# Token layer of an audio tower: from two interleaved sequences in a loop to four, written out turn by turn

### Which function is being tuned?

```python
_, top_idx = jax.lax.top_k(q_norm, k_top)            # k_top = 102
q = q * mask[..., None]
scores = jnp.einsum('bhld,bhmd->bhlm', q, k) * scale
probs = jax.nn.softmax(scores, axis=-1)
attn = jnp.einsum('bhlm,bhmd->bhld', probs, v)
attn_out = attn @ o_w + o_b
h1 = _layernorm(x + attn_out, ln1_g, ln1_b)
ff = jax.nn.relu(h1 @ f1_w + f1_b) @ f2_w + f2_b
h2 = _layernorm(h1 + ff, ln2_g, ln2_b)
fused = h2 + attn_out
y = conv1d(fused, conv_w, width 3) + conv_b
y = max over pairs of tokens of relu(y)
```

### Which lines change?

Four sequences are in work in one turn: `n` (keys, values and queries prepared), `b` (scores, probabilities, sums of values), `o` (division, placement, output projection, first layer norm, first feed-forward matmul) and `f` (second feed-forward matmul, second norm, convolution, pooling). The parts of the four are interleaved in each engine's order, and the 34 turns are written out with no loop. PSUM is divided anew: four banks for scores (and for the first feed-forward matmul), one for turned probabilities, one mixed, and two for keys, values and sums. The scores of four heads are now issued back to back, twice in a turn, each still with all 128 contraction rows. The arithmetic of every part stays as it was; `statistics` is now followed by its aggregation in the same function.

```diff
-def turns(eng, turn):
-
-    turn((0, 0), None)
-    turn((1, 0), (0, 0))
-    with eng.Fori(0, PAIRS - 1) as p:
-        turn((0, p + 1), (1, p))
-        turn((1, p + 1), (0, p + 1))
-    turn(None, (1, PAIRS - 1))
-
...
+        score_bank = [ps(f"score{j}") for j in range(4)]
+        turned_bank = ps("turned")
+        mixed_bank = ps("mixed")
+        sums_bank = [ps(f"sums{u}") for u in range(2)]
...
+        HEADS = (0, 2, 4, 6, 1, 3, 5, 7)
+        HALF_HEADS = H0 // 2
+
+        def seq(i):
+            return i if 0 <= i < B else None
+
+        def all_turns(turn):
+
+            for i in range(-1, B + 2):
+                turn(seq(i + 1), seq(i), seq(i - 1), seq(i - 2))
...
+                def turn(n, b, o, f):
+                    following = None if b is None else seq(b + 2)
+                    if following is not None:
+                        take_columns(following)
+                        gather(following, range(4))
+                    if f is not None:
+                        inverse_root(2 * f + 1)
+                        gain_shift_2(f)
+                    if following is not None:
+                        gather(following, range(4, 6))
+                    if b is not None:
+                        shift_x(b)
+                    if following is not None:
+                        gather(following, range(6, H0))
+                    if o is not None:
+                        inverse_root(2 * o)
+                        gain_shift_1(o)
+                        shift_h1(o)
+
+                for i in range(2):
+                    take_columns(i)
+                    gather(i, range(H0))
...
+                def score(i, half):
+                    u = i % 2
+                    if half == 0:
+                        pe.wait_ge(q_diag_ready, i + 1)
+                        pe.wait_ge(kT_ready, i + 1)
+                        if i >= 2:
+                            pe.wait_ge(ff_act, 2 * (i - 1))
+                            pe.wait_ge(ff_dve, 2 * (i - 1))
+                    else:
+                        pe.wait_ge(probs_ready, H0 * i + HALF_HEADS)
+                    for j in range(HALF_HEADS):
+                        nc.tensor.matmul(score_bank[j][0:TOP, :], q_diag[u][:, HEADS[HALF_HEADS * half + j], :], kT[u][:, :],
+                                         start=True, stop=True).then_inc(scores_done[j], 1)
+
...
+                def turn_h1(i):
+                    pe.wait_ge(h1_ready, i + 1)
+                    pe.wait_ge(ao_ready, i + 1)
+                    pe.wait_ge(v_ready, min(i + 3, B))
+                    transpose(sums_bank[i % 2], h1[i % 2]).then_inc(h1_turned, 1)
...
+                def turn(n, b, o, f):
+                    if b is not None:
+                        score(b, 0)
+                    if f is not None:
+                        down(f)
+                    if b is not None:
+                        turn_probs(b, 0)
+                    if n is not None:
+                        project_keys(n)
+                    if b is not None:
+                        sum_values(b, 0)
+                        turn_probs(b, 1)
+                    if o is not None:
+                        place_outputs(o)
+                    if b is not None:
+                        sum_values(b, 1)
+                        score(b, 1)
+                        turn_probs(b, 2)
+                    if o is not None:
+                        turn_attention(o)
+                    if b is not None:
+                        mean_value(b)
+                        sum_values(b, 2)
+                        turn_probs(b, 3)
+                    if o is not None:
+                        project_out(o)
+                    if b is not None:
+                        sum_values(b, 3)
+                        turn_probs(b, 4)
+                    if f is not None:
+                        turn_fused(f)
+                    if n is not None:
+                        project_values(n)
+                    if b is not None:
+                        sum_values(b, 4)
+                        turn_probs(b, 5)
+                    if f is not None:
+                        convolve(f)
+                    if b is not None:
+                        sum_values(b, 5)
+                        turn_probs(b, 6)
+                    if o is not None:
+                        turn_h1(o)
+                    if n is not None:
+                        turn_queries(n, b, f)
+                    if b is not None:
+                        sum_values(b, 6)
+                    if o is not None:
+                        up(o, (0, 1))
+                    if b is not None:
+                        turn_probs(b, 7)
+                    if o is not None:
+                        up(o, (2, 3))
+                    if f is not None:
+                        turn_pooled(f)
+                    if b is not None:
+                        sum_values(b, 7)
...
+                def turn(n, b, o, f):
+                    if b is not None:
+                        for m in range(HALF_HEADS):
+                            raise_scores(b, m)
+                        copy_probsT(b, 0)
+                    if n is not None:
+                        copy_kT(n)
+                    if b is not None:
+                        copy_probsT(b, 1)
+                        copy_probsT(b, 2)
+                    if o is not None:
+                        copy_attnT(o)
+                    if b is not None:
+                        raise_scores(b, 4)
+                        copy_mean(b)
+                        copy_probsT(b, 3)
+                        raise_scores(b, 5)
+                        raise_scores(b, 6)
+                        copy_probsT(b, 4)
+                    if f is not None:
+                        copy_fusedT(f)
+                    if b is not None:
+                        raise_scores(b, 7)
+                        copy_probsT(b, 5)
+                    if f is not None:
+                        rectify_pooled(f)
+                    if b is not None:
+                        copy_probsT(b, 6)
+                    if o is not None:
+                        copy_h1T(o)
+                        rectify(o, 0)
+                    if b is not None:
+                        copy_probsT(b, 7)
+                    if o is not None:
+                        rectify(o, 2)
+                    if f is not None:
+                        copy_h(f)
...
+                def turn(n, b, o, f):
+                    if o is not None:
+                        divide(o)
+                    if b is not None:
+                        for m in range(HALF_HEADS):
+                            least_score(b, m)
+                    if o is not None:
+                        split(o)
+                    if f is not None:
+                        add_h1(f)
+                        statistics(f, 2 * f + 1)
+                    if b is not None:
+                        mark_place(b, 0)
+                        mark_place(b, 1)
+                    if f is not None:
+                        normalize_2(f)
+                    if o is not None:
+                        add_mean(o)
+                    if b is not None:
+                        mark_place(b, 2)
+                        mark_place(b, 3)
+                        for m in range(HALF_HEADS, H0):
+                            least_score(b, m)
+                        mark_place(b, 4)
+                        mark_place(b, 5)
+                    if o is not None:
+                        add_x(o)
+                        statistics(o, 2 * o)
+                    if n is not None:
+                        shift_v(n)
+                    if b is not None:
+                        mark_place(b, 6)
+                    if o is not None:
+                        normalize_1(o)
+                    if b is not None:
+                        mark_place(b, 7)
+                    if f is not None:
+                        pool_pairs(f)
+                    if n is not None:
+                        spread_queries(n)
+                    if o is not None:
+                        rectify(o, 1)
+                        rectify(o, 3)
...
```

More of the change, by code:

```diff
@@ L298, in token_layer @@
         low = two("low", [P, H0])
-        probs = two("probs", [P, 2, L])
-        probsT = two("probsT", [P, 2, LT, TOP])
+        probs = sb("probs", [P, H0, L])
+        probsT = sb("probsT", [P, 2, LT, TOP])
         place = two("place", [P, H0, L], BF16)
[L302 to L307, removed]
+        o_scale = sb("o_scale", [P, H0])
+        o_top = sb("o_top", [P, H0, HD0])
+        o_rest = sb("o_rest", [P, H0, HD0])
+        o_part = sb("o_part", [P, 3, D], BF16)
+        attn = sb("attn", [P, LT, D])
+        attnT = sb("attnT", [P, L])
         ao_shift = two("ao_shift", [P, LT, D])
@@ L313, in token_layer @@
         h1 = two("h1", [P, LT, D])
[L314 to L321, removed]
+        h1T = sb("h1T", [P, L])
```

(236 more changed lines are left out.)

467 lines of the change are left out of this document (143 added, 324 removed).

### Where does the old version spend its time?

The page is one execution under the profiler, slowest core; times in us unless marked ns, Lnnn a source line. Parts: engine busy times, 40 slices in busy tenths (PEclk is TensorE's granted clock), DMA queues, the critical chain, the costliest instruction groups (busy, mean ns, idle before and its releaser), DMA issues. The chain is left out here.

```text
span 4744.7 us, 71528 instructions
## 1 busy us (share of the span) xinstructions
PE 3500.2 (74%) x23803; PEld 2672.9 (56%) x23804; DVE 2636.6 (56%) x7587; ACT 1594.7 (34%) x3152; POOL 2145.1 (45%) x2285
## 2 busy tenths in 40 slices
PE   5488888888888699999996315773877776799970
PEld 4355655565556366666664214552666665688860
DVE  5455555455555366666664589114676766445552
ACT  3132333233233256656663103221222221354440
POOL 0444444444444344444442100771247676766666
PEclk6688888898888799999997555776988888799995
DMA  4100000000000440000000300443001011666662
GB/s 143 32 16 14 10 15 14 10 15 14 12 12 6 193 172 1 1 1 1 1 1 16 100 0 1 98 77 80 1 16 36 30 35 44 188 213 204 204 203 57
DMA packets 230791, 271.90 MB, mean 57 GB/s; under 512 B 44555, under 2 KB 156139, under 8 KB 230507
## 3 DMA queue, kind: packets, MB, share of 16 engines
q1 hardware_dynamic: 184618, 206.62, 13.6%
q0 software_dynamic: 45952, 62.46, 6.0%
HBM read 129.27 MB, written 139.49 MB: 57 GB/s over the span
## 5 line engine op out<-in xcount | busy, mean ns | idle before, releaser
L2549 POOL DMA_INDIRECT pair_rows<-f_n,f_slots x384 | 378.7, 986 | 160.2 <-issue 108.9
L2561 POOL DMA_INDIRECT f_gath<-done_rows,f_slots x384 | 362.4, 944 | 177.5 <-issue 115.2
L420 POOL DMA_INDIRECT t_q_top<-q_rows,t_top_col x272 | 301.2, 1107 | 108.9 <-issue 108.9
L1084 POOL TENSOR_TENSOR w_qk<-w_t 128x512 f32<-128x512 f32 x128 | 162.7, 1271 | 387.6 <-DVE w_t L1355 387.6
L676 ACT ACTIVATE t_probs<-t_bank,t_low 102x512 f32<-102x512 f32 x256 | 175.9, 687 | 471.1 <-DVE t_low L785 471.1
L785 DVE TENSOR_REDUCE t_low<-t_bank 102x1 f32<-102x512 f32 x256 | 175.8, 687 | 211.9 <-PE t_bank L534 205.2
L1377 DVE CUSTOM_DVE_ANT_0 w_masked<-w_bank,w_win_mask 128x128 f32<-128x128 f32 (+1 forms) x512 | 162.0, 354 | 222.7 <-PE w_bank L1176 222.7
L428 POOL TENSOR_TENSOR t_rstd<-t_mean_var,t_eps 128x4 f32<-128x4 f32 x64 | 12.9, 202 | 599.8 <-DVE t_mean_var L752 599.8
L534 PE MATMUL t_bank<-t_kT,t_q_diag 128*102 128x512 f32 x512 | 263.7, 607 | 21.6 <-DVE t_q_diag L777 21.6
L1280 ACT ACTIVATE w_probs<-w_masked,w_bias,w_root 128x128 f32<-128x128 f32 (+1 forms) x512 | 252.7, 542 | 74.2 <-DVE w_bias L1381 74.2
L2639 PE MATMUL f_bank<-d_mid,d_inv 128*128 128x128 f32 x768 | 177.9, 330 | 70.3 <-ACT d_mid L2878 70.3
(11 more groups left out here) (435 smaller groups left out, 9543.9 us busy)
## 6 DMA issues: line engine op xcount, KB each, us to landing
pair_rows<-w_zeros SPq DMA_DIRECT2D x80, 512.0 KB, 6.6
f_xg<-pair_rows SPq DMA_DIRECT2D x160, 256.0 KB
done_rows<-f_yg SPq DMA_DIRECT2D x160, 256.0 KB
q_xT<-in_xT SPq DMA_DIRECT2D x32, 256.0 KB, 2.7
q_rows<-q_q SPq DMA_DIRECT2D x32, 256.0 KB, 2.8
t_xT<-in_xT SPq DMA_DIRECT2D x32, 256.0 KB, 2.7
t_x<-in_x SPq DMA_DIRECT2D x32, 256.0 KB, 3.1
sum<-r_zeros SPq DMA_DIRECT2D x16, 512.0 KB, 5.8
```

Source lines behind the costliest of these rows:

```text
L420: pool.indirect_dma_start(out=q_top[u][0:TOP, h * HD0:(h + 1) * HD0], out_offset=None, in_=dram["q_rows"], in_offset=bass.IndirectOffsetOn ...
L1084: nc.gpsimd.tensor_tensor(qk[u][:, t, w, :], t1[u][:, r % 2, :, :].rearrange("p h c -> p (h c)"), t2[u][:, r % 2, :, :].rearrange("p h c - ...
L2549: pool.indirect_dma_start(out=keep.pair_rows[c], out_offset=bass.IndirectOffsetOnAxis(ap=slots[:, t * TOP_K + k:t * TOP_K + k + 1], axis=0 ...
L2561: pool.indirect_dma_start(out=gath[t % GATHERED][:, k, :], out_offset=None, in_=keep.done_rows[c], in_offset=bass.IndirectOffsetOnAxis(ap= ...
```

### What were the times without the change?

| what | before |
|---|---|
| median of 3 runs | 4747.08 us |
| profiled execution | 4746.4 us (span 4744.7 us) |
| busy in the span: PE, DVE, POOL, ACT | 3500.2, 2636.6, 2145.1, 1594.7 us |
| 800 to 1000 us (token layer): PE, DVE, POOL, ACT busy | 166.29, 105.48, 84.13, 59.31 us |
| granted TensorE clock there | 0.88 |
| DMA busy share there | 0.06 |
| first and last TensorE work of the token layer | 172 and 1599 us |

### What was expected?

TensorE was taken to bound the token layer; 8 us less in 31 full turns (248 us), less some 25 us for filling and draining, gave 4747 - 223 = about 4524 us, range 4455 to 4630 us.

### Faster or slower?

New time over old: 0.950, so faster.

| what | before | after |
|---|---|---|
| median | 4745.59 us (4 runs) | 4507.23 us (4505.88 to 4508.96, 4 runs) |
| ratio, 95% interval | | 0.950 (0.948 to 0.952) |
| span of the profiled execution | 4744.7 us | 4505.9 us |
| mean turn, placement to placement | (1552.06 - 198.31) / 31 = 43.67 us | (1310.02 - 207.78) / 31 = 35.56 us |

What follows compares the result with a forecast made beforehand.

Steps and rivals of the forecast that it cites:

- the low clock behind the wait: After TensorE's 3.79 us wait before placement: clock 0.50 for five us, 0.78 for four; full clock saves 3.3 us a turn.
- the upper level: TensorE's granted clock in the changed turns: expected to stay high, leaving 37.4 - 3.3 = 34 us of work.
- its two windows: Stretches behind the wait before placement: clock 0.50 and 0.78, reckoned as 5.00 x 0.50 + 3.56 x 0.22 = 3.3 us.
- The small waits: TensorE's remaining waits in a turn of the changed kernel, put at 2.5 us.
- the two places that it had named as tight: First norm's chain over GpSimd ahead of the turned h1, and output sums ahead of the new values; no separate size.
- The turn of 44.5 us that it started from: Token layer of the kernel before, between two turnings of the queries: 951.35 - 906.82 = 44.5 us.
- one more turn: Filling and draining the longer pipe, with its chains in the open, gives back some 25 us.
- The way to slower: GpSimd's two norm chains end too late for TensorE: 34 + 14.5 = 48.5 us a turn, about 4896 us; slower 0.02.

### Why was the prediction right?

**The main cause: TensorE no longer stands still for other engines.** The prediction said that matmuls of other sequences would stand wherever TensorE waited. In the kernel before, TensorE waited 6.9 us of a mean turn of 43.67 us, 3.7 us of them for VectorE's division chain ahead of the placement (the 96 small matmuls that put the selected rows in their places). In the changed kernel other sequences' matmuls stand in these places; the waits are 0.6 us, and the turn is 35.56 us. So waits are 6.2 of the 8.1 us. This is shown by putting one of them back: with VectorE's splitting step issued later, TensorE waited 5.46 us before the placement, the turn was 42.92 us and the kernel took 4739.0 us. Four sequences, the written-out turns, the new banks and scores in fours were all still there, TensorE stood 6.2 us a turn in all, and all but 7 us of the gain was gone.

**The clock is the smaller part.** The prediction reckoned 3.3 us a turn for the low clock behind the wait, and expected the upper level throughout. The first half held: with the wait put back the granted clock is 0.50 and then 0.70 in the ten us behind it, and TensorE's work is 36.7 us a turn, 3.4 us above the 33.35 us of a turn at full clock. The second half did not: the work fell from 36.8 to 34.9 us a turn and not to 34 us, because in 13 of 28 turns the clock drops to the lower of its two levels (1.2 and 2.4 GHz) with no wait ahead of it, behind the 96 placement matmuls of 16 columns. With 32 of them it fell there in none of 28 turns; the six falls left came behind the wait of 0.5 to 1.0 us for the turned h1 (the output of the first norm), as a second fall did in three turns of the changed kernel. The prediction's reading that TensorE is busy throughout behind the wait is not quite right: in the second of its two windows it is so for 3.56 of 4 us, and the 3.3 us were reckoned with that. The Trainium skill ("TensorE: Matmul & The Clock Gate", section "What's actually happening") says that "the default state is throttled, and activity releases the throttle". For the wait of 5.46 us this trace agrees: over five us of it, with TensorE busy for 0.09 us, the mean clock is 0.77, and 0.50 over the next five. The falls behind the placement, to a mean of 0.67 over five us in which TensorE is busy for all five, come from these rows alone.

**The small waits were over-estimated.** The prediction kept 2.5 us a turn for them, and 0.6 us is left, nearly all of it ahead of the turned h1, one of the two places that it had named as tight. The errors in work (0.9 us too little) and in waits (1.9 us too much) go opposite ways, so 36.5 us a turn was forecast and 35.56 us came. The turn of 44.5 us that it started from was one of the longer ones, the mean was 43.67 us; so the gain was put at 8.0 us a turn and measured at 8.1 us. That it came so close is luck in part: the two turns were put 0.8 and 0.9 us too long.

**Filling and draining.** 25 us were allowed for one more turn; about 5 us were lost. Some 7 us went in the later stages, whose code is unchanged (3138.8 us against 3131.3 us; 3131.6 to 3136.6 us in the other profiled executions); no run explains them. So the time came 17 us below the 4524 us forecast.

**The way to slower did not happen.** GpSimd's two norm chains were to hold TensorE for 14.5 us a turn if they ended too late. They held it for 0.5 us, all at the first norm; other sequences' matmuls now lie between each norm and its use.

**What was ruled out.** Writing the turns out changes nothing: with that alone the kernel before took 4750.84 us (ratio 1.0006, 0.9994 to 1.0018). One reordering within two sequences is no substitute either: with the convolution issued ahead of the placement the kernel took 4781.07 us, as the filled wait of 3.79 us reappeared as four of 1.43, 0.68, 0.78 and 0.68 us, and TensorE's work rose to 38.5 us a turn at the lower clock. What share of the gain would come with four sequences but the scores one head at a time was not tried; the waits between scores, exponentials and turned probabilities that the trace before shows (18.6 + 3.1 us in 18 turns) put it, by my estimate, at some 1.2 us a turn beside the clock. So the shares of the new banks and of the scores in fours are not shown apart from that of the four sequences.

### What carries over to other kernels?

When one engine is the bound and runs its list in order, add up its waits and its busy time per turn, and price each step of a new order by whether the input is made while other work runs; here that sum was right within 1 us a turn. Filling a wait with work that covers another wait gained nothing here; the gain came with work from more sequences in flight. A single late step on another engine can undo nearly all of it, so after such a reordering look for the one wait that is left.

### What did the runs show of the hardware that was not expected?

TensorE's granted clock fell with no idle time in TensorE's record ahead of the fall: the eight instructions of four scores took 6.60 us behind a gapless run of 96 placement matmuls (mean clock 0.67 and 0.65), and 3.66 us in other turns behind the same run. It came in groups of three or four turns with four full-speed turns between; what decides which, no run shows. With 32 placement matmuls the fall at this place was gone in all 28 turns.

Small VectorE operations took 4.5 to 5.6 times as long beside a GpSimd operation: a cast of 102x128 took 0.22 us, and 1.24 us where a GpSimd addition of 1.26 us had just begun; it ended 0.08 us after the addition. A subtraction went from 0.29 to 1.32 us. The Trainium skill ("SBUF — State Buffer", section "SBUF: two separate sides") says that the two engines share one pair of ports, which one of them holds for a whole instruction; these rows agree, and the 2.0 us that the two steps gained account for TensorE's wait of 5.46 us where 3.65 us had been reckoned. The kernel before had this too: two steps of its division chain took 0.92 and 1.17 us beside GpSimd additions, where such steps take 0.29 and 0.22 us alone, so by the same reading part of its wait of 3.79 us was GpSimd's doing.
